# Side items of a linear-attention kernel sorted within their slots, one gate projection moved to the last slot

**Trace summary.** The page is one execution under the profiler, slowest core; times in us unless marked ns, Lnnn a source line. Parts: engine busy times, 40 slices in busy tenths (PEclk is TensorE's granted clock), DMA queues, the critical chain, the costliest instruction groups (busy, mean ns, idle before and its releaser), DMA issues. The chain is left out here.

```text
span 1303.7 us, 50178 instructions
## 1 busy us (share of the span) xinstructions
PE 1253.9 (96%) x21288; PEld 999.1 (77%) x21288; DVE 987.9 (76%) x2139; ACT 829.0 (64%) x1533; POOL 873.1 (67%) x948
## 2 busy tenths in 40 slices
PE   5999999999999999999999979999999999999998
PEld 3777787787777788778877867777777777777776
DVE  4789798887888988988888867687666666666665
ACT  5466767667766665766766644666666666666664
POOL 5466577568558657756855875677777776777775
PEclk9899999999999999999999969999999999999999
DMA  8000000000000000000000000000000000000000
GB/s 233 31 4 4 4 4 4 3 4 4 4 4 4 4 4 4 4 3 4 4 3 4 3 3 1 1 9 9 9 9 17 9 9 9 9 9 9 10 9 17
DMA packets 18126, 15.86 MB, mean 12 GB/s; under 512 B 2816, under 2 KB 15472, under 8 KB 17904
## 3 DMA queue, kind: packets, MB, share of 16 engines
q1 hardware_dynamic: 17904, 12.65, 3.4%
HBM read 8.45 MB, written 4.19 MB: 10 GB/s over the span
## 5 line engine op out<-in xcount | busy, mean ns | idle before, releaser
L1441 POOL TENSOR_TENSOR HGL<-HG,HGH 128x512 fp32r<-128x512 f32 x222 | 288.1, 1302 | 148.7 <-ACT HGH L1374 147.2
L1042 DVE TENSOR_TENSOR Z<-Z,TT 128x512 f32<-128x512 f32 x384 | 263.8, 727 | 34.6 <-PE L L760 24.5
L1478 DVE TENSOR_TENSOR TU<-SG,U 128x512 f32<-128x512 f32 x176 | 120.1, 682 | 128.0 <-PE U L329 69.2
L1418 ACT ACTIVATE SG<-G 128x512 f32<-128x512 f32 x224 | 133.3, 595 | 112.1 <-PE G L329 111.9
L1374 ACT ACTIVATE HGH<-HG 128x512 fp32r<-128x512 f32 x224 | 140.6, 627 | 36.8 <-DVE HG L1482 32.5
L1482 DVE TENSOR_TENSOR HG<-TU,C 128x512 f32<-128x512 f32 x176 | 120.9, 687 | 6.1
L757 PEld LDWEIGHTS L<-Z 64*64 64x64 f32 x6144 | 103.0, 138 | 25.9 <-DVE Z L1042 19.4
L841 ACT ACTIVATE Z<-PJ 128x512 f32<-128x512 f32 x64 | 38.4, 601 | 128.1 <-PE PJ L329 128.1
L757 PE MATMUL L<-Z 64*64 64x32 f32 x6144 | 114.0, 223 | 5.0 <-DVE Z L1042 3.7
L967 POOL TENSOR_TENSOR Z<-Z,AL 128x512 f32<-128x512 f32 x64 | 87.4, 1376 | 43.4 <-ACT Z L851 24.1
L1067 DVE COPY_PREDICATED AC<-MASK,L 128x512 f32<-128x512 uint32 x128 | 109.7, 857 | 0.0
(11 more groups left out here) (204 smaller groups left out, 3134.2 us busy)
## 6 DMA issues: line engine op xcount, KB each, us to landing
out<-X SPq DMA_DIRECT2D x15, 256.0 KB, 2.3
GUR<-in_L_ffn_w_gate SPq DMA_DIRECT2D x1, 704.0 KB, 16.7
GUR<-in_L_ffn_w_up SPq DMA_DIRECT2D x1, 704.0 KB, 7.0
WD<-in_L_ffn_w_down SPq DMA_DIRECT2D x1, 704.0 KB, 4.6
X<-in_L_attn_x SPq DMA_DIRECT2D x2, 256.0 KB, 3.6
Z<-in_L_attn_Wk SPq DMA_DIRECT2D x1, 256.0 KB, 3.1
Z<-in_L_attn_Wa SPq DMA_DIRECT2D x1, 256.0 KB, 4.1
Z<-in_L_attn_Wq SPq DMA_DIRECT2D x1, 256.0 KB, 4.3
```

The lines of the kernel that those rows point to most:

```text
L1042: nc.vector.tensor_tensor(z, z, run, ALU.mult).then_inc(s.up, 1)
L1418: nc.scalar.activation(SG[0:rows, n % 2, :], G[n % 2][0:rows, :], ACT.Silu).then_inc(s.silu_done, 1)
L1441: nc.gpsimd.tensor_tensor(HGL[0:rows, n % RING, :], HG[0:rows, n % RING, :], HGH[0:rows, n % RING, :].bitcast(F32), ALU.subtract).then_inc ...
L1478: nc.vector.tensor_tensor(TU[:, n % 2, :], SG[:, n % 2, :], U[n % 2][:, :], ALU.mult).then_inc(s.tu_done, 1)
```

**Timings so far.**

- time before, median of 3 runs: 1300.12 us (1299.5 to 1301.6)
- span of the profiled execution: 1303.7 us
- TensorE matmul busy: 1253.9 us (96%)
- VectorE busy: 987.9 us (76%)
- GpSimd busy: 873.1 us (67%)
- ScalarE busy: 829.0 us (64%)
- TensorE busy from 200 to 400 us (attention): 195.36 us of 200, granted clock 1.00
- VectorE, ScalarE, GpSimd in the same stretch: 168.08, 137.61, 134.26 us

**Reference program.**

```python
xn = layernorm(layernorm(x)) * gamma + beta
q, k, v = heads(xn @ Wq), heads(xn @ Wk), heads(xn @ Wv)
alpha = sigmoid(heads(xn @ Wa + ba))
k = k / max(norm(k), 1e-12)
def step(S, (q_t, k_t, v_t, a_t)):
    S = a_t[:, None] * S + k_t[:, None] * v_t[None, :]
    return S, einsum('ji,j->i', S, q_t)
x = x + layernorm(concat(outs) @ Wo + residual)
x = x + layernorm(moe(layernorm(x)))
```

**Patch.** Within four slots the items are put in another order, and two items change their slots: query 2 moves from (0, 2) to (0, 3), and the next group's gate 1 from (1, 5) to (1, 6). On ScalarE the call of `spread` in the second half, which stood ahead of taking gate 1, now stands where the selector of slot (1, 5) is reached, on which ScalarE itself does nothing.

```diff
             BESIDE = {(0, 0): [("r", -1, 2), ("r", -1, 3), ("w", -1, 2)],
                       (0, 1): [("k", 0, 2), ("w", -1, 3), ("kv", -1, 1)],
-                      (0, 2): [("k", 0, 3), ("s", 0, 2), ("q", 0, 2)],
-                      (0, 3): [("q", 0, 3), ("s", 0, 3)],
+                      (0, 2): [("s", 0, 2), ("k", 0, 3)],
+                      (0, 3): [("q", 0, 2), ("q", 0, 3), ("s", 0, 3)],
...
-                      (1, 2): [("k", 1, 0), ("l", -2, 0), ("a", 1, 0)],
+                      (1, 2): [("l", -2, 0), ("k", 1, 0), ("a", 1, 0)],
                       (1, 3): [("f", 0, 0), ("k", 1, 1)],
                       (1, 4): [("s", 1, 0), ("q", 1, 0)],
-                      (1, 5): [("q", 1, 1), ("s", 1, 1), ("a", 1, 1)],
-                      (1, 6): [("a", 1, 2), ("a", 1, 3)]}
+                      (1, 5): [("q", 1, 1), ("s", 1, 1)],
+                      (1, 6): [("a", 1, 1), ("a", 1, 2), ("a", 1, 3)]}
...
                         for it in plan[g, c, l]:
-                            if (c, l) == (1, BLOCKS) and it[0] == "a":
+                            if (c, l) == (1, BLOCKS) and it[0] == "s":
                                 spread(g, c)
                             take(it)
```

**Outcome.** Run time went up by 2.6%.

The changed kernel took 1333.82 us (median of 4 runs, 1332.6 to 1336.55) against 1299.81 us for the kernel before in the same comparison: ratio 1.0264, 95% interval 1.0243 to 1.0285. It is 34 us slower. The forecast of 1312.5 us had the direction, and its range ended at 1322.

A forecast was written before the change was run, and what follows sets the result against it. TensorE's queue was taken to set the pace in the attention part, its remaining waits ending on ScalarE. 0.8 + 0.4 - 0.3 = 0.9 us for each of 15 group changes, about 13 us, gave 1312.5 us, between 1297 and 1322.

The forecast's parts named there:

- Gate 1 in the last slot: At the group's end, gate 3 waits for gate 1's bank, read after placing level 5: next group 0.8 us later.
- Query 2 behind level 3: In slots of levels 2 and 3, query 2 is taken behind the normalisation, delaying pair 3's selector: 0.4 us per group.
- Fewer passages between full and part array: Three passages fewer between full-array and part-array matmuls, 0.15 to 0.2 us each; about 0.3 us gained per group remains.
- The opposite case: At group ends, ScalarE reaches the spread earlier, gate 3 does not wait: 0.6 us per group, 1291 us; faster had 0.17.

**Why the change was slower, and where the prediction was wrong.**

The main cause is two new waits of TensorE, which had been busy for 98% of the attention part. Once a group a gate projection waits until ScalarE has read the bank it needs (18.2 us in all, before none), and once a group level 3 waits for VectorE's update (11.1 us in all, before 0.4). A lowered clock behind some of these waits adds to them. The two moves weigh about the same: the gate move alone made the kernel 15.6 us slower, the query move alone (with key 3 and the selector swapped) 15.8 us, both together 34 us, and with both waits taken out the rest of the change took 1303.58 us against 1301.94 (ratio 1.0015, 1.0000 to 1.0031).

**Gate 1 in the last slot: the step was right, slightly under-sized.** The prediction said that gate 3 waits for the bank of gate 1, because ScalarE now places level 5 (1.17 us) ahead of reading gate 1, and put 0.8 us on each group change. The trace shows gate 3 waiting 1.19 us behind the read of gate 1 and the next group's first level 1.0 us late; over 15 groups the second halves grew from 335.4 to 349.4 us. Reading gate 1 ahead of the placing, with TensorE's order untouched, took this wait from 18.2 us in total to 0.7 and the kernel from 1333.82 to 1314.32 us. In the traces 12.3 us of the return lie in these second halves; most of the rest goes with the clock, which fell in no group of that trace.

**Query 2 behind level 3: the step that failed.** The prediction put 0.4 us per group there, and gave as reason that the selector of pair 3 (matmuls that sum squares of keys) would wait for query 2's bank, which ScalarE reads behind the normalisation of the coming tile. That wait is there, but small (0.23 us). What happens is one slot earlier: level 3 waits 0.75 us for VectorE's update of level 2. VectorE was close to setting the pace there before the change too, and level 3 starts 10.5 us after the group's first level in both kernels. Before, query 2 ran in time in which TensorE would otherwise have waited; behind level 3 it is added to a slot with no such time. Level 4 starts 1.1 us later, about half of it is absorbed by level 5, and the halves c = 0 with an undisturbed clock grow by 0.5 to 0.9 us. The timeline of before held this: VectorE starts the update of level 2 at 310.80 us, 9.56 us after the group's first level and behind a queue of merges and state steps, and TensorE starts level 3 at 311.74, as query 2 is done. In the changed kernel this update starts 9.69 us after the first level, so nothing that is taken out ahead of level 3 can bring it up by more than a few tenths. With query 2 moved and key 3 and the selector left in their order, level 3 waits the same 0.74 us and the kernel takes 1320.85 us, so the swap is not the cause.

**The clock: a term the prediction did not have.** In four groups of the profiled execution the granted clock fell to 0.5 (1.2 GHz). In three it fell during the wait of level 3 or at most 1.1 us behind it, once after a stretch of 4 us in which TensorE was busy for 2.95; in the fourth it fell right behind the wait of gate 3, after 4 us with 2.58 busy. Those first halves took 29.0 us and three times 26.2 to 26.4 us, others 24.8 to 25.1: some 8 us, of which one half alone has 4. (This was the slowest of the four runs, at 1336.55 us, so the share in the median of 34 us may be smaller.) Before the change the clock stayed at 1.00 over these groups. The strongest sign that waits of this kind bring the fall is the kernel in which only the items within two slots were sorted. There TensorE waited 1.99 us for a bank that VectorE had not emptied, the clock fell in 13 of 15 groups, 64 level matmuls took 1.94 us in place of 1.14, and the kernel took 1391.51 us. The Trainium skill, "TensorE: Matmul & The Clock Gate", section "A second HAM failure mode: psum-queue depth-cycling", tells of a kernel in which short idle times between groups of matmuls, as it went round its PSUM banks, made the clock swing between its two levels. The traces here agree in part: behind waits of 0.75 to 2 us the clock fell to 0.50, but not each time. The length of the wait alone does not decide it: with the gate move alone TensorE waited 1.1 to 1.5 us at each group change and the clock stayed at 1.00, while in the changed kernel it fell behind one of 15 such waits. Why the fall comes only in some groups stays open.

**Fewer passages between full and part array: no gain.** The prediction took 0.3 us per group for them, from a first matmul of 0.50 us behind a part-array item and 0.40 behind a projection. The shorter matmuls are there. In the slot behind level 2 of the second half, where the router's logits were put ahead of two projections, TensorE's last projection ends 0.3 us sooner after level 2 (3.35 us after the start of level 2 at 346.45, before it was 3.67 after 332.69). But the stretch from level 2 to level 5 lasts 9.0 us in both kernels. Level 3 starts 3.41 us after level 2, 0.2 us sooner than before (3.60), and there the gain ends: VectorE's update of level 2 starts 13.77 us later in the changed trace, as level 2 itself does (13.76), its update of level 3 starts 5.66 us after level 2 in both, and level 4, which needs it, starts after 6.37 and 6.38 us. With both waits removed and two of the three passages still saved the kernel is not faster than before. The timeline of VectorE's pairs of updates and TensorE's weight loads of levels 3 and 4, in the kernel before:

```profile
335.31 1.33 DVE L1042 TENSOR_TENSOR Z<-Z,TT 128x512 f32<-128x512 f32 x2
...
336.29 1.02 PEld L757 LDWEIGHTS L<-Z 64*64 64x64 f32 x64 [0.36 <-DVE Z L1042]
...
338.35 1.26 DVE L1042 TENSOR_TENSOR Z<-Z,TT 128x512 f32<-128x512 f32 x2
...
339.06 1.16 PEld L757 LDWEIGHTS L<-Z 64*64 64x64 f32 x64 [0.50 <-DVE Z L1042]
```

and the changed kernel:

```profile
349.08 1.32 DVE L1042 TENSOR_TENSOR Z<-Z,TT 128x512 f32<-128x512 f32 x2
...
349.86 1.15 PEld L757 LDWEIGHTS L<-Z 64*64 64x64 f32 x64 [0.49 <-DVE Z L1042]
...
352.11 1.26 DVE L1042 TENSOR_TENSOR Z<-Z,TT 128x512 f32<-128x512 f32 x2
...
352.82 1.16 PEld L757 LDWEIGHTS L<-Z 64*64 64x64 f32 x64 [0.56 <-DVE Z L1042]
```

**The sum.** The prediction had 0.8 + 0.4 - 0.3 = 0.9 us a group, 13 us in all. In the traces it is about 0.9 us for the gate (14.0 us), 1.25 us for the half with the query (18.7 us, of which about 8 from the clock, 1.5 of these behind the gate's wait), and nothing given back: 32.7 us over the 15 groups. The opposite case, 1291 us, rested on ScalarE reaching the spread (its copy of merged blocks) earlier, so that gate 3 would not wait. It did not: the query read, the selector and the spread of this half all start 13.76 us later in the changed trace, like its level 2.

VectorE's busy time grew by 30 us (987.9 to 1017.7) and looks like a cause, but it cost little. In the second halves the update of level 6 now starts while GpSimd multiplies queries by gates, and a pair of updates takes 2.09 us in place of 1.29, 11 us in all; another 13 us lie in the updates of level 6 in the first halves. With the gate read early the pair still took 2.08 us and VectorE was busy for 1020.0 us, and the second halves came down from 349.4 to 337.1 us all the same (before the change 335.4). The Trainium skill, "GPSIMD Engine Reference", section "1. Specifications", says that GpSimd shares its SBUF interfaces with VectorE, with contention for VectorE's instructions that have two SBUF inputs. The updates here are such, and the trace agrees.

**What to carry to other kernels.**

Ahead of moving work out of a slot, look at what the next item in that slot waits for: work that fills the time of another engine is free where it stands, and where it goes it can cost its length. Where banks go round, an order is also an assignment of banks to readers, so follow each item to the one two places ahead and to the engine that empties it, at the time at which that engine gets there. On a kernel whose TensorE is busy 98% of the time, price a new wait above its own length, as the clock may fall behind it (here in three groups of 15 at one place, in one of 15 at the other).

**What the runs showed of the hardware that was not expected.**

- At or right behind a wait of 2 us in a stretch that was otherwise full the granted clock went from 1.00 to 0.50 in 13 of 15 groups, in most of them for about 10 us. That cost about 4 us more than the wait itself: halves of 30.3 us where the two without the fall took 26.0 and 26.1, and the kernel before 24.2.
- At waits of 0.22 and 0.75 us within 2 us of each other the clock fell in three of 15 groups. Behind a wait of 1.1 to 1.5 us between projections it fell in one of 15 in that same trace, and in none of 15 where that wait stood alone.
- VectorE's two-input updates stretch from 1.29 to 2.09 us for a pair when GpSimd's two-input product (1.27 us) runs beside them.
